# Written-out orders at both ends of a software pipeline, and second buffers for its last part

### What does this kernel compute?

```python
# per batch; x and ctx are 128 x 256
x = gated_attention_window(x, ctx)     # L0: 16 heads of 16, output gate, RMS norm
x = near_attention(x, ctx, idx)        # L1: each token sees 3 rows of the context
x = x + attention(ln(x), ln(ctx))      # L2 "sa": 16 heads of 64, relative bias
x = x + attention(ln(x), ln(ctx))      # L2 "ca": the same with other weights
x = x + mamba2(x)                      # L3: 8 heads of 64, state of 128, conv of 4 taps
x = x + cross_attention(ln(x), ctx)    # L3 "c3": 8 heads of 32
```

### Which lines change?

The strings of the loop are changed, and it has 11 turns. The opening stays. Nine parts between it and the loop (batches 0 to 3) and ten behind it (batches 12 to 15) get strings of their own, HEAD and TAIL, one letter for each part of a batch; "x" in HEAD is the folding of the late weights on GpSimd. Part 4 of batch 15 works in the buffers and PSUM banks of part 2, which have no further user by then, and so can be under way beside part 4 of batch 14. The spare multiplications of the phases "filling", "draining" and "closing" go, and some in part 4 of batch 15 come.

```diff
@@ -117,18 +117,31 @@
 
 
 ORDER = {
-    "PE": "3143124314323143241312413114214432143421421312421414",
-    "Activation": "434324314314412131312413123142231422414",
-    "DVE": "4123121411444342314334314214442241214141112314",
-    "Pool": "4242113441112",
+    "PE": "3134142134321314312314241123414432143421421312421414",
+    "Activation": "344341324311414123312143123142231422414",
+    "DVE": "2112414131444314233434123414442241214141113214",
+    "Pool": "4231141441212",
+}
+
+
+HEAD = {
+    "PE": "bbabacaabacbabcbbababababbcbccbbcecdeccecdfegfeefdeeegfefdfedeffedfefgfdfeeidididifgighighihgihfihihigfighighihgihi",
+    "Activation": "abacabbcbababbaabacbbcbcccccedfefegfeefefegfdedefdefddgefddiiigihihfigihgfihighgihhghi",
+    "DVE": "bbababababaaabbbabcbbbcbcbedccdeceecfedefffffefefedfefedffedefedfeiiifiidgihhghgggihihgihihifiiigih",
+    "Pool": "ababbbabecedxfdfeeffeidhiighiih",
+}
+
+TAIL = {
+    "PE": "bdbadbacdbabdbdadabddadcaaabcabdabadbcadcdafdaceefecfdccdcefefgefggfeegfefgfgefeigegigegieieiihihiihiihjhjhjhhhjjhhjhjjjhjjhjhjjj",
+    "Activation": "ababbadbaddadadcddbabbabdcbdacadaefecefcecdccefefgfegffgffgegiggegeiieihhiiihihihjhjjhjjjhjhhjhjjj",
+    "DVE": "ccddabdaddabaadababadbaacabaadabadddcaeddeccdceeeecfdgegfefgfeeffeegggfegeegiiehiiiihhhhihjhjhjhjjhjhhjhjhjjhjjjjhjj",
+    "Pool": "caacddbdaadedecgeefggihhjjhhjj",
 }
 
 
 SPARE = {
     "opening": {"l0_p0": 9, "l0_m0": 1, "l0_m1": 1, "back0": 1, "near_k": 1, "turn_o1": 8},
-    "filling": {"l0_p0": 4, "l0_m0": 1, "back0": 2, "center0": 1, "near_k": 1, "sa_m": 1},
-    "draining": {"m_hat": 2, "m_xbc": 1, "m_heads": 4, "hat3": 2, "q3": 1, "c3_p": 5, "c3_m": 1},
-    "closing": {"m_xbc": 2, "m_seg": 11, "m_xh": 1, "m_heads": 4, "m_back": 2, "hat3": 2, "q3": 1, "c3_p": 12, "c3_m": 1},
+    "drainingj": {"m_xbc": 2, "m_seg": 9, "m_xh": 1, "m_heads": 4, "hat3": 2, "q3": 1, "c3_p": 9, "c3_m": 1},
 }
 
 
@@ -245,17 +258,28 @@
 
...
 
-        at4 = {}
-        place = 0
-        for n, width in enumerate((896, UNIT, 768, UNIT, UNIT, UNIT)):
-            at4[n] = A4[:, place:place + width]
+        class Work4:
+
+            def __init__(m, blocks, Gm, x4, x5, psum, part):
+                m.Gm, m.x4, m.x5, m.part = Gm, x4, x5, part
+                m.Pc, m.Pd, m.P_4 = psum[:, 0:BANK], psum[:, BANK:2 * BANK], psum
+                m.acc, m.gated = blocks[0][:, 0:CD], blocks[0][:, 0:DI]
+                m.th, m.E_at, m.PT3, m.junk3 = blocks[1][:, 0:CD], blocks[1], blocks[1], blocks[1][:, 0:DI]
+                m.xbcT, m.kk3, m.oT3 = blocks[2][:, 0:CD], blocks[2][:, 0:D], blocks[2][:, 0:D]
+                m.xnT3, m.hat3, m.aV, m.probs3 = blocks[3][:, 0:D], blocks[3][:, D:2 * D], blocks[3], blocks[3]
+                m.thz, m.dbx, m.bk3 = blocks[4][:, 0:DI], blocks[4][:, DI:2 * DI], blocks[4]
+                m.sz, m.v3, m.q3 = blocks[5][:, 0:DI], blocks[5][:, 0:D], blocks[5][:, D:2 * D]
+
+        at4, place = [], 0
+        for width in (CD, UNIT, CD, UNIT, UNIT, DI, T):
+            at4.append(A4[:, place:place + width])
             place += width
-        acc, gated, Gm = at4[0][:, 0:CD], at4[0][:, 0:DI], at4[0][:, CD:CD + T]
-        th, E_at, PT3, junk3 = at4[1][:, 0:CD], at4[1], at4[1], at4[1][:, 0:DI]
-        xbcT, kk3, oT3 = at4[2][:, 0:CD], at4[2][:, 0:D], at4[2][:, 0:D]
-        xnT3, hat3, aV, probs3 = at4[3][:, 0:D], at4[3][:, D:2 * D], at4[3], at4[3]
-        sz, v3, q3 = at4[4][:, 0:DI], at4[4][:, 0:D], at4[4][:, D:2 * D]
-        thz, dbx, bk3 = at4[5][:, 0:DI], at4[5][:, DI:2 * DI], at4[5]
+        work4 = [Work4(at4, at4[6], x4, x5, P_4, 4),
+                 Work4([Q2["sa"][:, 0:CD], K2["sa"][:], V2["sa"][:, 0:CD], PA2["sa"][:], PB2["sa"][:], inT[:]],
+                       Q2["sa"][:, CD:CD + T], x2, xa, X2["sa"], 2)]
+
+        def W4(t):
+            return work4[t.last]
 
         pad_at = PB2["ca"][:, 0:T].bitcast(I32)
...
@@ -300,11 +324,12 @@
 
         _soft = [("nm", 2 * HU), ("sm", 2 * HU), ("rc", 2 * HU)]
         _norm = [("bn", 6), ("mv", 2), ("r", 1), ("r1", 1), ("ssq", 1), ("ssq1", 1), ("t1", 2)]
+        _mamba = [(n, HM) for n in ("dtp", "ab", "u", "den", "s", "sq", "po", "dt", "a")]
         small_places = {
             1: _soft + _norm + [("ms", 2), ("cr", 2), ("w", NEAR * H1), ("dn", H1)],
-            2: _soft + _norm,
+            2: _soft + _norm + _mamba,
             3: _soft + _norm,
-            4: _soft + _norm + [(n, HM) for n in ("dtp", "ab", "u", "den", "s", "sq", "po", "dt", "a")]}
+            4: _soft + _norm + _mamba}
         small = {}
         for k, parts in small_places.items():
...
@@ -316,7 +341,10 @@
             return t[:, lo:hi] if a is None else t[:, lo + a:lo + b]
 
         LAYER = {"sa": 0, "ca": 1}
-        PART = {"l0": 1, "sa": 2, "ca": 3, "c3": 4}
+        PART = {"l0": 1, "sa": 2, "ca": 3}
+
+        def part_of(t, L):
+            return W4(t).part if L == "c3" else PART[L]
         ident = C("ident")
         CONSTS_IN = 6 * 16
...
@@ -336,8 +364,9 @@
                 self.n = value(1, 1)
                 self.next = value(1, 2)
                 self.unit = [value(2, 1), value(2, 2)]
-
-        def in_turn(eng, order, stages, restart, ahead=lambda where, name: None):
+                self.last = i is None and b == B - 1
+
+        def in_turn(eng, engine, stages, restart, ahead=lambda where, name: None):
 
             def run(t, name, where="loop"):
                 ahead(where, name)
@@ -345,8 +374,18 @@
                     stage(t)
 
             def phase(turns, where="loop"):
-                for part, name in merged(order, stages, turns):
+                for part, name in merged(ORDER[engine], stages, turns):
                     run(turns[part], name, where)
+
+            def mixed(order, turns, where):
+                own = {k: [name for name in PARTS[part] if name in stages] for k, (part, b) in turns.items()}
+                known = {k: at(b) for k, (part, b) in turns.items()}
+                assert all(order.count(k) == len(v) for k, v in own.items())
+                for k in order:
+                    if k == "x":
+                        run(at(0), "fold4")
+                    else:
+                        run(known[k], own[k].pop(0), where + k)
 
             def at(b, i=None, known=None):
                 return Turn(eng, b, i, known)
@@ -356,19 +395,16 @@
             for name in OPENING:
                 run(first, name, "opening")
             restart()
-            phase({2: at(0), 1: at(1)}, "filling")
-            run(first, "fold4")
+            mixed(HEAD[engine], {"a": (2, 0), "b": (1, 1), "c": (3, 0), "d": (2, 1), "e": (1, 2),
+                                 "f": (4, 0), "g": (3, 1), "h": (2, 2), "i": (1, 3)}, "filling")
             restart()
-            phase({3: at(0), 2: at(1), 1: at(2)})
-            with eng.Fori(0, B - 3) as i:
+            with eng.Fori(0, B - 5) as i:
+                known = {}
+                phase({4: at(1, i, known), 3: at(2, i, known), 2: at(3, i, known), 1: at(4, i, known)})
                 restart()
-                known = {}
-                phase({4: at(0, i, known), 3: at(1, i, known), 2: at(2, i, known), 1: at(3, i, known)})
-            restart()
-            phase({4: at(B - 3), 3: at(B - 2), 2: at(B - 1)})
-            restart()
-            phase({4: at(B - 2), 3: at(B - 1)}, "draining")
-            phase({4: at(B - 1)}, "closing")
+            mixed(TAIL[engine], {"a": (4, B - 4), "b": (3, B - 3), "c": (2, B - 2), "d": (1, B - 1), "e": (4, B - 3),
+                                 "f": (3, B - 2), "g": (2, B - 1), "h": (4, B - 2), "i": (3, B - 1), "j": (4, B - 1)},
+                  "draining")
 
         def need_by(eng):
...
@@ -693,90 +729,105 @@
 
 
             def m_turn(t):
+                m = W4(t)
                 need(t, "m_hat")
-                turn(Pc, hat3, KD).then_inc(sem["m_hatT"], 1)
+                turn(m.Pc, m.hat3, KD).then_inc(sem["m_hatT"], 1)
...
@@ -1161,7 +1222,7 @@
                         need(t, "xa")
                         stats(3, xa[:], "ca_var")
                     else:
-                        dve.tensor_tensor(x4[:], xc[:], X[:, 0:D], ALU.add).then_inc(sem["x4"], 1)
+                        dve.tensor_tensor(W4(t).x4[:], xc[:], X[:, 0:D], ALU.add).then_inc(sem["x4"], 1)
 
                 return {f"{L}_hat": [hats], f"{L}_q": [queries],
                         **{f"{L}_s{w}": [lambda t, w=w: softmax_low(t, L, w, (PA2, PB2)[w][L][:], X, lambda h: bias[:, LAYER[L], w, h * T:(h + 1) * T])]
...
@@ -1171,30 +1232,33 @@
 
 
             def m_normed(t):
+                m = W4(t)
                 need(t, "m_rstd", "x4")
-                dve.tensor_scalar(hat3, x4[:], sm(4, "r"), None, ALU.mult).then_inc(sem["m_hat"], 1)
+                dve.tensor_scalar(m.hat3, m.x4[:], sm(m.part, "r"), None, ALU.mult).then_inc(sem["m_hat"], 1)
 
             def m_gate(t):
...
@@ -793,11 +844,11 @@
             
             def spare(where, name):
 
```

(133 more changed lines are left out.)

52 lines of the change are left out of this document (30 added, 22 removed).

### Where does the old version spend its time?

The page is one execution under the profiler, slowest core; times in us unless marked ns, Lnnn a source line. Parts: engine busy times, 40 slices in busy tenths (PEclk is TensorE's granted clock), DMA queues, the critical chain, the costliest instruction groups (busy, mean ns, idle before and its releaser), DMA issues.

```text
span 1320.3 us, 28500 instructions
## 1 busy us (share of the span) xinstructions
PE 1254.7 (95%) x9842; PEld 1014.6 (77%) x9842; DVE 866.9 (66%) x3381; ACT 780.9 (59%) x2658; POOL 320.5 (24%) x750
## 2 busy tenths in 40 slices
PE   5787999999999999999999999999999999999877
PEld 3465778878878778878878788878878788877665
DVE  3645657767676767767676767767676767664533
ACT  3152746676585656676575656676575756655431
POOL 2104022231414122231414122231414131221220
PEclk8998999999999999999999999999999999999998
DMA  7810100101010100101010100101010100000000
GB/s 257 311 41 4 42 5 9 45 0 48 4 48 4 40 12 8 44 0 48 4 48 4 40 12 8 44 0 48 4 48 4 40 12 8 33 1 9 5 4 5
DMA packets 28592, 44.45 MB, mean 34 GB/s; under 512 B 4710, under 2 KB 20614, under 8 KB 28044
## 3 DMA queue, kind: packets, MB, share of 16 engines
q1 hardware_dynamic: 26252, 31.41, 7.2%
q0 software_dynamic: 2304, 12.58, 2.7%
HBM read 37.64 MB, written 6.34 MB: 33 GB/s over the span
## 4 chain that ended last, share of the span: by engine, by line
PE 89%; DVE 4%; ACT 3%; issue 1%; POOL 1%; DMA 1%; SPq 0%; DVEq 0%; POOLq 0%; another core or an unknown queue 0%
PE psum L501 57%; PE psum L495 11%; PE psum L661 5%; PE psum L680 5%; PE psum L550 3%; PE psum L713 2%; PE psum L570 1%; PE psum L760 1%; PE psum L726 1%; ACT sa_p L820 1%; PE psum L595 1%; ACT A L820 1%; PE psum L773 1%; PE psum L798 1%; DMA A<-in_rel 0%
## 5 line engine op out<-in xcount | busy, mean ns | idle before, releaser
L820 ACT ACTIVATE A<-A,small_ 128x128 f32<-128x128 f32 x384 | 148.4, 397 | 21.1 <-DVE small_ L1030 21.1
L812 ACT ACTIVATE A<-psum 128x1024 f32<-128x1024 f32 (+1 forms) x96 | 67.2, 699 | 100.6 <-PE psum L495 93.2
L1314 POOL TENSOR_SCALAR small_<-small_ 128x1 f32<-128x1 f32 x96 | 18.6, 193 | 436.6 <-DVE small_ L1044 327.3
L1030 DVE CUSTOM_DVE_ANT_0 A<-psum,cst 128x128 f32<-128x128 f32 x256 | 56.6, 286 | 90.1 <-PE psum L550 90.1
L495 PE MATMUL psum<-cst,A 128*128 128x128 f32 x608 | 93.3, 279 | 9.5 <-DVE A L1095 2.7
L820 ACT ACTIVATE sa_p<-sa_p,small_ 128x128 f32<-128x128 f32 x256 | 98.8, 393 | 3.1 <-DVE small_ L1030 3.1
L820 ACT ACTIVATE ca_p<-ca_p,small_ 128x128 f32<-128x128 f32 x256 | 98.7, 389 | 1.8 <-DVE small_ L1030 1.7
L1197 DVE SCALAR_TENSOR_TENSOR A<-psum,half_cw,A 128x127 f32<-128x127 f32 (+2 forms) x288 | 75.2, 340 | 32.8 <-ACT A L924 32.8
L1418 POOL TENSOR_TENSOR small_<-small_,neg_half 128x1 f32<-128x1 f32 x16 | 9.0, 565 | 326.1 <-DVE small_ L1228 326.1
L495 PEld LDWEIGHTS psum<-cst,A 128*128 128x128 f32 x608 | 68.5, 142 | 25.6 <-issue 4.4
L501 PEld LDWEIGHTS psum<-A,Wmi 128*128 128x128 f32 x640 | 74.1, 192 | 11.4 <-issue 11.3
(11 more groups left out here) (218 smaller groups left out, 3199.6 us busy)
## 6 DMA issues: line engine op xcount, KB each, us to landing
inT<-in_tokT SPq DMA_DIRECT2D x16, 256.0 KB
kv_rows<-A SPq DMA_DIRECT2D x16, 256.0 KB
ctx_in<-in_ctx SPq DMA_DIRECT2D x16, 128.0 KB, 2.0
A<-bias_rows SPq DMA_DIRECT2D x1, 2048.0 KB, 9.8
Wsakv<-in_wsa_kv SPq DMA_DIRECT2D x1, 2048.0 KB, 11.8
Wcakv<-in_wca_kv SPq DMA_DIRECT2D x1, 2048.0 KB, 11.8
ctx_end<-in_tokT SPq DMA_DIRECT2D x16, 128.0 KB
out<-x_out SPq DMA_DIRECT2D x16, 128.0 KB, 1.7
```

Of the source, the lines that this page charges most:

```text
L812: return act.activation(out, in_, ACT.Copy)
L820: ins = act.activation(p[:, h * T:(h + 1) * T], p[:, h * T:(h + 1) * T], ACT.Exp, scale=-1.0, bias=sm(part, "nm", w * HU + h, w * HU + h + 1),
L1030: ins = dve.tensor_tensor_reduce(p[:, at], scores[:, at], extra(h), 1.0, TOP, ALU.add, ALU.min, sm(PART[L], "nm", w * HU + h, w * HU + h + 1))
L1314: then(pool.tensor_scalar(t, src, scale, eps, ALU.mult, ALU.add))
```

### How fast was the old version?

| | before |
|---|---|
| median of the timed runs | 1317.44 us |
| the profiled execution | 1322.45 us |
| its span in the trace | 1320.3 us |
| TensorE multiplying (PE) | 1254.7 us, 95% |
| TensorE loading weights (PEld) | 1014.6 us, 77% |
| VectorE (DVE) | 866.9 us, 66% |
| ScalarE (ACT) | 780.9 us, 59% |
| GpSimd (POOL) | 320.5 us, 24% |
| TensorE's share of the chain that ended last | 89% |

### Faster or slower?

The kernel needs nearly the same time, 0.42% less.

The kernel takes 1312.92 us after the change (median of nine runs, 1310.10 to 1314.10), against 1318.34 us before (nine runs, 1316.48 to 1321.61): a ratio of 0.9958, 95% interval 0.9947 to 0.9968. That is 5.4 us or 0.4% faster, inside the half per cent, where 40 us were forecast. The profiled execution of before was 4 us above its median, with a granted clock (the mean share of TensorE's full speed) of 0.84 in its first 33 us against 1.00 after, so the spans differ by more, 1320.3 against 1310.9 us.

What follows compares the result with a forecast made beforehand. The loop was taken as bound by TensorE, busy 921.59 of 922 us, so only the two ends could gain: 1317.4 - 12 (filling) - 28 (draining) = 1277 us, range 1262 to 1297.

Steps and rivals of the forecast that it cites:

- The sign: Whole kernel: faster, with a chance of 0.93, against 0.04 for within half a per cent and 0.03 for slower.
- the drain: Last two stretches: 45 us of idle time and spare multiplications carry no result; the change gives back 28 us.
- the new filling: Ahead of the steady loop: reordered folding and a third and fourth batch fill gaps, giving back 12 of some 20 us.
- the idle time between the opening and the steady turns: 132 us before the steady stretch: 16.0 us of TensorE idle time, plus ten spare multiplications of 4.3 us.
- GpSimd's late folding of weights: End of GpSimd's filling phase: 112.3 to 123.0 us lies on the chain, and GpSimd's queued work waits behind it.
- written-out code replaces it without new work for TensorE: Loop: written-out code replaces two turns and adds no TensorE work.
- strongest way to the other side: Loop: changed orders open about 4 us of waiting in each of 11 turns, 44 us; ends near 1322 us; slower 0.03.
- The 71 us: Steady loop: length of one turn, taken as 922 us by about 13 turns.
- the last parts of batches 14 and 15 can run side by side: Drain: two last parts, 23 us useful TensorE time each, need 46 us and nearly fill one 51.7 us stretch.
- the last stretch: Final 51.7 us: one batch's last part runs alone, TensorE idles 14.2 us, useful TensorE time about 23 us.
- the last chain remains serial: End of the drain: a reason for giving back only 28 of the 45 us.
- the 29 spare multiplications that stay: Drain: 29 spares of 0.43 us each remain, a reason for giving back only 28 of 45 us.

### Why was the prediction wrong?

The kernel takes 1312.92 us where 1277 us were forecast (1262 to 1297). The sign was right, by the drain alone; the size was not: the change gained 5.4 us of 40. The main cause is that the new filling, forecast as a gain of 12 us, is a loss of 9.4 us: the kernel with all of the change but the new filling and the new loop strings takes 1302.89 us, and with the new filling put back as well 1312.27 us. The drain gained 15.3 us of the 28 forecast.

**The filling: the step that failed.** The prediction took the idle time between the opening and the steady turns, some 20 us with the spare multiplications, as room that more batches and a better order would fill, and named GpSimd's late folding of weights as the first hole. The fold did leave the chain of waits. But TensorE's idle time did not go: with the same loop strings and drain it is 16.5 us with the old filling and 16.0 us with the new one from 60 to 180 us, and behind that, from 180 to 270 us, 0.03 us against 10.25 us. The prediction compared only the stretch that had waits. The change also rewrote the turn behind it, which had none to lose. Of that turn the prediction said only that written-out code replaces it without new work for TensorE, and so it put the waits of the new strings there at nothing.

The new strings carry batch 0 ahead and the others back. With the loop strings of before and the new drain, batch 0's result is ready at 243.1 us in place of 251.8, but batch 1's at 333.2 in place of 325.9. Batch 1's first part ends at 117.8 us in place of 107.2 and batch 2's at 191.9 in place of 177.1. From 180 to 270 us TensorE then waits for these first parts among others. Three of the four longest of its waits there (us in total, times, longest):

```profile
PE psum L631 <- DVE A L1160: 1.8, 1, 1.8
PE psum L537 <- DVE x L1197: 1.7, 2, 1.4
...
PE psum L531 <- DVE A L1156: 1.2, 1, 1.2
```

All three rows are VectorE's stages of the first part, the end of the windowed attention (L1156, L1160) and the result of the near attention (L1197), of batches 2 and 3. They are 4.7 of the 10.25 us; with the old filling TensorE waits for none of them from 180 us on. That batch 0's head start is what makes them late is argued from these times. Taking over only the first two parts of the new filling took 1309.38 us and only the first five 1316.32 us, so neither leading piece of it was a gain, but these pieces have waits and a lower clock of their own.

**The loop: forecast as unchanged.** The prediction's strongest way to the other side was waits opened by the new loop strings, 4 us in each turn. TensorE still waits for nothing there, yet a turn takes 74.28 us in place of 74.03, and with the old loop strings it takes 74.04 us. The kernel's time, however, was the same with either (1312.27 and 1312.92 us), so this is at most a small term, not the way in which the gain was lost. The 71 us that the prediction gave a turn, 922 us by about 13 turns, were 74.03 us; its sum does not use them.

**The drain: right in kind, too large.** The prediction gave back 28 of 45 us of waits and spare multiplications because the last parts of batches 14 and 15 can run side by side. With the new drain alone the kernel took 1302.89 us, 15.3 us less than before, and with one set of buffers under strings that differ only where the two last parts were merged 1340.46 us, with batch 15's result 53.9 us behind batch 14's in place of 8.6 us. So under these strings the second set carries the gain. What was mis-sized is the last stretch. Batch 15's last part is nearly one serial chain through all engines. From its input (the last of the lines below) to its result it took 1317.8 - 1263.6 = 54.2 us before, alone, and 1308.4 - 1254.0 = 54.4 us after, beside batch 14's. The instruction that writes the input, for all 16 batches, before and then after:

```profile
L1164 DVE TENSOR_TENSOR x<-xc,psum x16: 399/401/415, 181.7 to 1263.6; 128x256 f32<-128x256 f32 x16
```

```profile
L1225 DVE TENSOR_TENSOR x<-xc,psum x16: 414/414/422, 140.3 to 1254.0; 128x256 f32<-128x256 f32 x16
```

Counted from batch 11's result the input comes after 1263.6 - 1071.6 = 192.0 us before and 1254.0 - 1077.6 = 176.4 us after. The 15.6 us between them are the whole gain of the drain: batch 14's last part is put off (its result comes 222.2 us after batch 11's in place of 196.7), so that batch 15 gets to its own sooner. The chain at the end did not shrink by this. Its 54.4 us were taken at a granted clock of 0.99, the 54.2 us before at 0.94; with the old loop strings in the kernel after it took 57.0 us, at 0.94. The chain of waits after, in its last 40 us (start, length, what), shows why:

```profile
1271.27 3.88 PE psum L849 x18
1275.15 1.73 PE psum L753 x4
...
1281.20 1.73 PE psum L849 x8
...
1284.01 1.14 DVE sa_q L1289 x4
...
1285.89 0.64 ACT sa_k L996
...
1286.57 2.90 PE psum L537 x16
...
1289.50 0.50 DVE xa L1301
...
1299.11 3.20 ACT sa_p L871 x16
...
1302.56 1.24 DVE sa_p L1101
1303.80 0.04 issue
1303.84 1.11 PE psum L531 x8
1304.95 0.02 issue
1304.97 1.03 ACT sa_k L863
```

Nearly every step is batch 15's (it works in the tiles named sa_ and xa), and each engine waits for the one before it; work of batch 14 beside it shortens none of these steps. The prediction saw this ("the last chain remains serial") and took off too little for it.

It also counted the 29 spare multiplications that stay as time not won, and nothing more. In the trace some of them stand in the chain itself (L849, in the first rows). Nine stand ahead of a stage of batch 15 (L753) that starts at 1275.0 us and whose last input was written by 1272.2 us, and four ahead of one that starts at 1282.9 us and whose input was written by 1281.1 us: together some 4.5 us. Before, no spare multiplication stands on the chain behind 1264 us. What the drain takes without them was not tried.

**The spare multiplications** were counted as waste to be won. Since TensorE's idle time stayed (65.6 us before, 68.1 after), their going is where busy time fell, 11.9 us in all; but at the ends of the pipeline they had mostly stood in gaps, and a gap without them is still a gap.

### What carries over to other kernels?

When a pipeline's filling is rewritten, look at the turn behind it as well: a turn in which the engine that sets the pace never waits can only lose, and a batch ahead of time is no gain if those behind it come late. At the drain, measure the serial chain of the last item first; here overlap moved its start, not its length. And try the two ends apart: here one gave 15 us, the other took 9, and their sum looked like hardly any change.

### What did the runs show of the hardware?

With the new loop strings a turn takes 0.25 us more and has no more idle time (from 300 to 1000 us TensorE is busy 699.6 of 700 us), so the 0.25 us lie in TensorE's busy time. A likely place is the change between multiplications of unlike tile shapes. The place behind one stage, TensorE's multiplications (PE) and weight loads (PEld), before:

```profile
577.17 0.36 PEld L495 LDWEIGHTS psum<-cst,A 128*128 128x128 f32 x3
577.28 0.49 PE L495 MATMUL psum<-cst,A 128*128 128x128 f32 x3
```

and after, where another stage follows the same one:

```profile
582.55 0.27 PEld L606 LDWEIGHTS psum<-A,vpair 128*32 128x32 f32 x12
582.55 0.43 PE L606 MATMUL psum<-A,vpair 128*32 128x128 f32 x8
```

Behind a 128x128 tile, the load of another 128x128 tile starts 0.11 us ahead of its multiplication, under the one before; that of a 128x32 tile starts with its multiplication. The step from the start of the last multiplication to that of the next is 0.11 us in the first place and 0.20 us in the second. A turn has hardly more changes of tile shape than before, 25 in place of 24. But behind three of the 25 the first step between two 128x512 multiplications takes 0.53 us, where before every step between two of them takes 0.43 us. That these places make up the 0.25 us was read from the traces, not tried alone. The Trainium skill, page "TensorE: Matmul & The Clock Gate", section "The mechanism", says that TensorE pulls a weight load ahead of multiplications under way when it goes to row groups that do not conflict or to the background weight buffer; the 0.11 us agree for like tiles, and the second pair of rows shows a load that was not pulled ahead.

VectorE's normalization of 128x1024 elements takes 1.22 us at the least, and took 2.63 us while GpSimd folded the late weights from 124.07 us on (VectorE's timeline after):

```profile
121.48 1.22 DVE L1101 TENSOR_TENSOR ca_p<-ca_p,small_ 128x1024 f32<-128x1024 f32 x1
125.66 2.63 DVE L1101 TENSOR_TENSOR ca_p<-ca_p,small_ 128x1024 f32<-128x1024 f32 x1
```

The Trainium skill, page "SBUF — State Buffer", section "SBUF: two separate sides", says that a VectorE operation with two SBUF inputs and a GpSimd operation that reads SBUF exclude each other; the 1.41 us more agree with that in kind, not in size: shut out until the first of the fold's two instructions ended at 127.7 us, it would have taken some 3.3 us.
